# A decoder layer with eight experts: rows kept in SBUF for the shared blocks and the scatter, and routed blocks of two kinds

### What does this kernel compute?

```python
# x: 32 x 128 x 256, ctx: 32 x 128 x 256; 16 heads of 16
x = layernorm(x + self_attention(x))
x = layernorm(x + cross_attention(x, ctx, mask))      # this is x2
logits = x2 @ gate_w.T                                # 4096 tokens, 8 experts
top_w, sel = top_k(softmax(logits), 2)
top_w = top_w / sum(top_w)
y[e] = gelu(x2 @ W1[e] + b1[e]) @ W2[e] + b2[e]       # 256 -> 1024 -> 256
sh = gelu(x2 @ sW1 + sb1) @ sW2 + sb2
x = layernorm(x2 + sum(top_w * y[sel]) + sh)
```

### What was edited?

The first ten shared blocks and all of the scatter now read x2 from SBUF: `x_first` holds tiles 0 to 3 and `x_rest` tiles 4 to 31, loaded once, four tiles to a transfer. The labels are written for all tiles at once. `x_rest` shares its memory with the weights of experts 0 and 1, so the weights are loaded in the order 2 to 7, then 1, then 0; the load of expert 0 waits for the last scatter and stands in the last of the ten shared blocks. The tiles are scattered from 19 up, then 0 to 18. The rows of the experts are laid out as 32 blocks of 256 rows of one expert and 4 blocks in which each tile of 128 rows has an expert of its own. In such a mixed block each up projection is done as two halves of 128 columns, and each Gelu as two of 128 columns; the down projection works by tiles as before.

```diff
 ROWS_OF = TILES * P
-BLOCKS = (TOP * TOKENS + EXPERTS * (ROWS_OF - 1)) // ROWS_OF
-MOST = TOKENS // ROWS_OF
+PAIRED = TOP * TOKENS // ROWS_OF
+MIXED = EXPERTS // TILES
+BLOCKS = PAIRED + MIXED
+ENTRIES = PAIRED + TILES * MIXED
+MOST = TOKENS // P
 SHARED = EXPERTS
 SHARED_BLOCKS = BATCH // TILES
 FIRST_SHARED = 10
 GROUP = 4
 GROUPS = BATCH // GROUP
 HALF = GROUP // 2
-RING = 4
-EARLY = 2
+EARLY = GROUP
+ORDER_OF_SHARED = (0, 1, FIRST_SHARED - 1, *range(2, FIRST_SHARED - 1), *range(FIRST_SHARED, SHARED_BLOCKS))
+SCATTERED_FIRST = TILES * FIRST_SHARED - 1
...
+        x_first = sb("x_first", [P, EARLY, ROW])
         xs = two("xs", [P, TILES, ROW])
-        x2_ring = [sb(f"x2_ring{k}", [P, ROW]) for k in range(RING)]
-        b1_now = two("b1_now", [P, HC])
+        b1_now = two("b1_now", [P, TILES, HC])
...
+        three_experts = sb("three_experts", [P, (PAIRED - 2) // 2], I32)
+
+        scope.append(resident)
+        x_rest = sb("x_rest", [P, BATCH - EARLY, ROW])
+        scope.pop()
+        resident.close()
 
         scope.append(routing)
+        w_all = sb("w_all", [P, EXPERTS, 2, PARTS, MATRIX], F16)
         oh1 = sb("oh1", [P, BATCH, EXPERTS])
...
         steps = sb("steps", [P, EXPERTS, MOST])
-        full = work[:, :, :].rearrange("p b e -> p (b e)")[:, 0:EXPERTS * MOST].rearrange("p (e k) -> p e k", e=EXPERTS)
-        ends = [sb(f"ends{k}", [P, EXPERTS]) for k in range(2)]
-        n_blocks = sb("n_blocks", [P, EXPERTS])
-        block_no = sb("block_no", [P, BLOCKS, EXPERTS])
-        past = sb("past", [P, BLOCKS, EXPERTS])
-        codes = [sb(f"codes{h}", [P, (BLOCKS - 2) // 2]) for h in range(2)]
-
-        w1 = sb("w1", [P, PARTS, EXPERTS, DC, HID], F16)
-        w2 = sb("w2", [P, PARTS, EXPERTS, HC, DIM], F16)
+        full = work[:, :, :].rearrange("p b e -> p (b e)").rearrange("p (e k) -> p e k", e=EXPERTS)
+        ends = [sb(f"ends{k}", [P, 2, EXPERTS]) for k in range(2)]
+        first_row = sb("first_row", [P, EXPERTS])
+        paired_rows = sb("paired_rows", [P, EXPERTS])
+        leap = sb("leap", [P, EXPERTS])
+        block_no = sb("block_no", [P, ENTRIES, EXPERTS])
+        past = scans[:, 0:ENTRIES * EXPERTS].rearrange("p (n e) -> p n e", e=EXPERTS)
+        codes = [sb(f"codes{h}", [P, (PAIRED - 2) // 2]) for h in range(2)]
...
+        def resident_tiles(b, n):
+
+            return x_first[:, b:b + n, :] if b < EARLY else x_rest[:, b - EARLY:b - EARLY + n, :]
...
+        def experts_of(eng, i):
+            if i < PAIRED:
+                return expert_of(eng, i)
+            return [expert_of(eng, PAIRED + TILES * (i - PAIRED) + t) for t in range(TILES)]
...
             def first_phase(i, half, par):
-                static = isinstance(i, int)
-                if not (static and i >= FIRST_SHARED - 2):
-                    load_after(0, i, par)
-                if 1 <= i < FIRST_SHARED - 2:
+                store_before(0, i, par)
+                if i == FIRST_SHARED - 2:
+                    sp.wait_ge(scattered[0], 2 * 16 * (BATCH - SCATTERED_FIRST))
+                    sp.wait_ge(scattered[1], 2 * 16 * SCATTERED_FIRST)
                     for k in range(2):
-                        load_ring(RING * i + k)
-                store_before(0, i, par)
-                if 1 <= i < FIRST_SHARED - 2:
-                    for k in range(2, RING):
-                        load_ring(RING * i + k)
-                if static and i == FIRST_SHARED - 2:
-                    for s in scattered:
-                        sp.wait_ge(s, 2 * 16 * BATCH // RING)
-                    load_after(0, i, par)
-                elif static and i == FIRST_SHARED - 1:
-                    load_after(0, i, par)
+                        load(1, k, k)
...
-                load_tile(k)
+            for g in (1, 4, 5, 6, 7, 2, 3):
+                load_resident(g)
...
-            pool.drain()
+            for b, tiles in ((0, x_first), (EARLY, x_rest)):
+                pool.iota(tiles[:, :, TOKEN], pattern=[[P, BATCH - EARLY if b else EARLY]], base=P * b, channel_multiplier=1,
+                          allow_small_or_imprecise_dtypes=True)
+            pool.drain().then_inc(tokens_set, 1)
             pool.wait_ge(places_ready, 1)
-            for k in range(RING):
-                pool.tensor_copy(x2_ring[k][:, DIM:], labels[:, k, :]).then_inc(first_labelled, 1)
-            pool.wait_ge(first_labelled, RING)
-            for b in range(BATCH):
-                g = b % RING
-                pool.wait_ge(ring_loaded[g], 16 * (b // RING) + 16)
-                if b >= RING:
-                    pool.wait_ge(labelled, b - RING + 1)
-                for place in (place1, place2):
-                    pool.indirect_dma_start(xs_rows, bass.IndirectOffsetOnAxis(place[:, b:b + 1], 0), x2_ring[g][:, :], None
-                                            ).then_inc(scattered[g], 16)
+            for late, tiles in enumerate((range(SCATTERED_FIRST, BATCH), range(SCATTERED_FIRST))):
+                for b in tiles:
+                    pool.wait_ge(tiles_in[b // GROUP], 16)
+                    for place in (place1, place2):
+                        pool.indirect_dma_start(xs_rows, bass.IndirectOffsetOnAxis(place[:, b:b + 1], 0), resident_tiles(b, 1)[:, 0, :],
+                                                None).then_inc(scattered[late], 16)
 
...
             def load_expert(e):
-                for w, loaded, of in ((w1, w1_in, w_parts[0]), (w2, w2_in, w_parts[1])):
-                    act.dma_start(w[:, :, bass.ds(e, 1)].rearrange("p a e c f -> p a (e c f)"), of[:, :, bass.ds(e * MATRIX, MATRIX)]
-                                  ).then_inc(loaded, 16)
-
-            def label(b):
-
-                g = b % RING
-                act.wait_ge(scattered[g], 2 * 16 * (b // RING))
-                act.activation(x2_ring[g][:, DIM:], labels[:, b, :], ACT.Copy).then_inc(labelled, 1)
-
-            EXPERTS_FIRST = 2
-            LABELS_FROM = 2
+                for k, loaded in enumerate((w1_in, w2_in)):
+                    act.dma_start(w_all[:, e, k], w_parts[k][:, :, bass.ds(e * MATRIX, MATRIX)]).then_inc(loaded, 16)
+
+            EXPERTS_OF = {0: 2, 1: 3, 2: 4, 3: 5, 4: 6, 5: 7, 6: 1, FIRST_SHARED - 1: 0}
...
-                    a = act.activation(hid[b % 2][:, at, :], up_psum[:, b, at * ROWS_OF:(at + 1) * ROWS_OF], ACT.Gelu,
-                                       bias=b1_now[par][:, m:m + 1], scale=unscale[:, 0:1])
+                    for t in range(TILES if mixed else 1):
+                        rows = slice(t * P, (t + 1) * P if mixed else ROWS_OF)
+                        a = act.activation(hid[b % 2][:, at, rows], up_psum[:, b, at * ROWS_OF:(at + 1) * ROWS_OF][:, rows], ACT.Gelu,
+                                           bias=b1_now[par][:, t, m:m + 1], scale=unscale[:, 0:1])
                 a.then_inc(hid_ready, 1)
...
-                        for e in range(EXPERTS_FIRST):
-                            load_expert(e)
                     if part == 0 and i == 1:
                         act.wait_ge(gap_ready, 1)
                         act.activation(weight2[:, :], top2[:, :], ACT.Exp).then_inc(gap_exp, 1)
-                    if part == 0 and 1 <= i <= EXPERTS - EXPERTS_FIRST:
-                        load_expert(EXPERTS_FIRST + i - 1)
-                    if part == 0 and i == LABELS_FROM:
-                        act.wait_ge(places_ready, 1)
-                    hidden(q, par, 0)
+                    mixed = part == 1 and isinstance(i, int) and i >= PAIRED
+                    hidden(q, par, 0, mixed)
                     if not (part == 2 and i == count - 1):
                         x_high(q + 1, 1 - par)
                     for b in range(1, BANKS):
-                        hidden(q, par, b)
-                        if part == 0 and LABELS_FROM <= i < LABELS_FROM + BATCH // RING - 1:
-                            for k in range(RING)[b - 1:b if b < BANKS - 1 else RING]:
-                                label((i - LABELS_FROM + 1) * RING + k)
+                        hidden(q, par, b, mixed)
+                        if part == 0 and i in EXPERTS_OF and b == (1 if i else 2):
+                            e = EXPERTS_OF[i]
+                            if e < 2:
+
+                                act.wait_ge(scattered[1 - e], 2 * 16 * (BATCH - SCATTERED_FIRST if e == 1 else SCATTERED_FIRST))
+                                act.wait_ge(xsT_ps, FIRST_SHARED if e == 0 else 3)
+                                act.wait_ge(x_biased_ready, FIRST_SHARED if e == 0 else 3)
+                            load_expert(e)
                     if part == 2 and i >= 3:
...
+                dve.tensor_scalar(ends[end][:, 0, :], ends[end][:, 0, :], float(PAIRED), None, ALU.min)
+                dve.drain()
+                dve.scalar_tensor_tensor(out=ends[end][:, 1, :], in0=ends[end][:, 0, :], scalar=float(-TILES), in1=ends[end][:, 1, :],
+                                         op0=ALU.mult, op1=ALU.add)
```

(134 more changed lines are left out.)

44 lines of the change are left out of this document (17 added, 27 removed).

### What does the profiler show before the change?

How to read it: one execution, slowest core, us unless ns; L and a number is a source line. 1 busy time by engine, 2 the same in 40 slices (tenths; PEclk the granted TensorE clock), 3 DMA queues, 4 the chain that set the end, 5 groups by cost and what they waited for, 6 DMA issues and landing times.

```text
span 1406.1 us, 33088 instructions
## 1 busy us (share of the span) xinstructions
PE 1206.8 (86%) x11200; PEld 992.9 (71%) x11201; DVE 973.4 (69%) x2123; ACT 685.7 (49%) x1601; POOL 473.9 (34%) x440
## 2 busy tenths in 40 slices
PE   4687888999899999999677979999999999999760
PEld 2465667677677667667466868989998989897650
DVE  3889777787887878786485546666666666665766
ACT  1345566667666666666343334444444444443332
POOL 4324344444544445552035531112111111112222
PEclk9899999999999999999899999999999999999985
DMA  5566233443334443340578731111111111111346
GB/s 188 168 176 185 71 109 122 135 138 114 104 122 134 134 134 125 111 127 32 189 254 297 242 117 49 42 52 46 41 44 49 42 46 49 45 40 51 122 158 225
DMA packets 105219, 162.78 MB, mean 116 GB/s; under 512 B 10301, under 2 KB 84542, under 8 KB 104896
## 3 DMA queue, kind: packets, MB, share of 16 engines
q1 hardware_dynamic: 93984, 128.27, 29.5%
q10 hardware_dynamic: 4352, 16.78, 3.3%
q0 software_dynamic: 6816, 16.86, 3.3%
HBM read 102.47 MB, written 61.23 MB: 116 GB/s over the span
## 4 chain that ended last, share of the span: by engine, by line
PE 46%; issue 19%; POOL 10%; DVE 10%; DMA 7%; ACT 2%; POOLq 2%; DVEq 1%; SPq 1%; ACTq 0%
PE up_psum L1650 16%; PE down_psum L1657 16%; POOL qk_rn L719 5%; DMA w_piece<-W 4%; PE ps_self L1472 2%; PE ps_cross L1472 2%; POOL xs_dram L793 2%; PE ps_scores L1501 2%; PE xT_psum L1634 2%; PE ps_cross L1481 2%; PE ps_scores L1584 2%; DMA xs<-x_dram 2%; DVE piece_max L1160 1%; DMA xs_dram<-x_ring,row_of 1%; PE ps_self L1466 1%
## 5 line engine op out<-in xcount | busy, mean ns | idle before, releaser
L957 ACT ACTIVATE hid<-up_psum,b_now,unscale 128x256 f32<-128x256 f32 x440 | 224.7, 561 | 352.9 <-PE up_psum L1650 318.3
L1650 PE MATMUL up_psum<-xsT,w 128*128 128x256 f16 x1872 | 255.3, 273 | 0.0
L1657 PE MATMUL down_psum<-w,hid_parts 128*128 x1872 | 255.3, 273 | 0.0
L805 POOL DMA_INDIRECT y_dram<-ys,row_of x78 | 78.1, 1002 | 376.4 <-DVE ys L1400 366.2
L1657 PEld LDWEIGHTS down_psum<-w,hid_parts 128*128 128x128 f16 x1872 | 183.2, 98 | 21.2
L1650 PEld LDWEIGHTS up_psum<-xsT,w 128*128 x1872 | 183.2, 98 | 20.8
L1225 DVE TENSOR_SCALAR hid_parts<-hid,scale 128x512 f16<-128x512 f32 x220 | 108.9, 495 | 122.3 <-ACT hid L957 122.1
L719 POOL TENSOR_TENSOR qk_rn<-qk_ss,minus_half 128x32 f32<-128x32 f32 x32 | 175.7, 5490 | 14.1 <-DVE qk_ss L1077 14.1
L1227 DVE SCALAR_TENSOR_TENSOR hid_parts<-hid,scale,hid_parts 128x512 f16<-128x512 f32 x220 | 167.6, 762 | 16.6
L712 POOL TENSOR_TENSOR rstd<-mv,minus_half 128x1 f32<-128x1 f32 x96 | 57.7, 601 | 344.7 <-DVE mv L1025 344.5
L882 ACT ACTIVATE S<-ps_scores,minus_max 128x128 f32<-128x128 f32 x512 | 135.9, 422 | 2.4 <-DVE minus_max L1108 1.7
(11 more groups left out here) (191 smaller groups left out, 1994.5 us busy)
## 6 DMA issues: line engine op xcount, KB each, us to landing
w_piece<-W SPq DMA_DIRECT2D x36, 512.0 KB, 3.8
w_piece<-W SPq DMA_DIRECT2D x48, 384.0 KB, 3.8
w_parts<-w_split SPq DMA_DIRECT2D x48, 384.0 KB, 3.1
w<-w_parts ACTq DMA_DIRECT2D x16, 1024.0 KB, 6.4
xs_dram<-empty SPq DMA_DIRECT2D x12, 903.0 KB, 5.7
xs<-xs_dram SPq DMA_DIRECT2D x39, 258.0 KB, 2.7
y_in<-y_dram SPq DMA_DIRECT2D x16, 512.0 KB, 6.1
x_in<-x SPq DMA_DIRECT2D x32, 128.0 KB, 2.1
```

The lines of the kernel that those rows point to most:

```text
L805: pool.indirect_dma_start(y_rows, bass.IndirectOffsetOnAxis(row_of[:, TILES * i + t:TILES * i + t + 1], 0), ys[par][:, t, :], None, bounds ...
L957: a = act.activation(hid[b % 2][:, at, :], up_psum[:, b, at * ROWS_OF:(at + 1) * ROWS_OF], ACT.Gelu, bias=b1_now[par][:, m:m + 1], scale=u ...
L1650: t = pe.matmul(up_psum[:, b, at:at + ROWS_OF], w1_of(e, a, c, m), xsT[par][:, x, c, :], start=(k == 0), stop=(k == len(products) - 1))
L1657: d = pe.matmul(down_psum[t][:, 0:DIM], hid_parts[par][:, h, m, t * P:(t + 1) * P], w2_of(e, a, m), start=(m == 0 and k == 0), stop=(m == ...
```

### What were the times without the change?

| | |
|---|---|
| median of 3 runs | 1422.04 us (1415.81 to 1424.21) |
| profiled execution | 1407.85 us, span 1406.1 us |
| TensorE busy (matmuls) | 1206.8 us, 86% |
| TensorE weight loads busy | 992.9 us, 71% |
| VectorE busy | 973.4 us, 69% |
| ScalarE busy | 685.7 us, 49% |
| GpSimd busy | 473.9 us, 34% |
| chain that ended last | PE 46%, issue 19%, POOL 10%, DVE 10%, DMA 7% |

### Faster or slower?

The edit saved 3.4% of the run time.

| | before | changed |
|---|---|---|
| median | 1420.65 us (1415.81 to 1424.21, 4 runs) | 1371.88 us (1367.95 to 1373.52, 4 runs) |
| ratio | 1 | 0.9655 (95% interval 0.9618 to 0.9692) |
| profiled execution, span | 1406.1 us | 1366.2 us |
| TensorE busy | 1206.8 us (86%) | 1178.0 us (86%) |
| VectorE, ScalarE, GpSimd busy | 973.4, 685.7, 473.9 us | 956.7, 675.2, 464.2 us |

The change is faster by 48.8 us in the medians and by 39.9 us between the two traces. A second comparison, on another occasion, gave 1410.08 to 1370.1 us, ratio 0.9712 (0.9677 to 0.9746). The changed kernel's median repeats to 2 us, and most of the distance between the two comparisons lies in the kernel before: its traced execution, at 1407.85 us, is faster than each of its four timed runs in the first comparison. What follows explains the 40 us that traces show.

A forecast was written before the change was run, and what follows sets the result against it. TensorE was taken to bound the routed stage, the scatter the stretch ahead of it. Terms -32.5 (blocks), -18 (idle), +4 (VectorE), +3.5 (expert 0) and +6 (mixed blocks) gave -37: 1422 to 1385 us, range 1370 to 1402.

The forecast's parts named there:

- Three fewer: Routed stage: three blocks fewer at 10.85 us each, all on the path that sets the end, give back 32.5 us.
- The forecast for this stretch: Ahead of the routed blocks: 18 us of idle time back, against 4 for VectorE's arithmetic and 3.5 for expert 0's load.
- The scatters: Ahead of the routed stage: with rows and labels resident, 64 scatters in a row need about 81 us, against 105.4.
- the last one's place: End of the scatter: the last scatter lands about 22 us earlier.
- VectorE's longer arithmetic: Before the first scatter, in TensorE's wait: about 8 more dependent steps to compute places, about 4 us.
- The load of expert 0: Begins only halfway through the last shared block; two transfers, maybe 8 us together, leave 3 to 4 us uncovered.
- The idle time given back: TensorE between first scatter issue and 830 us: of 19.4 us idle, 18 expected back.
- the mixed block: Routed stage: 48 up matmuls become 96 of half the columns; with partly shorter weight loads, 6 us in all.
- The possibility that I discounted: Mixed blocks: if a weight load stayed at 98 ns, a block would cost about 4.2 us more, 17 in all.
- attention as it was: Attention stage, before the shared blocks: taken as unchanged, like the tail, with no term in the sum.
- The way to a slower kernel: Scatters take 1.9 us beside expert weights, a mixed block 10 us more: about 1457 us; slower by over 1%: 0.01.

### Why was the prediction right in its range, and which of its steps were not?

The forecast was 37 us less, 1385 us, range 1370 to 1402; measured were 48.8 us less, 1371.88 us, and 40.0 us less, 1370.1 us, in a second comparison. The total was near the second of these because several errors cancelled.

Two causes of like size make the gain. The first is the layout of the routed blocks: 36 in place of 39, as forecast, for they are bound by TensorE at 10.9 us each. Three fewer were put at 32.5 us; with the four mixed blocks run as plain ones, both tiles by the weights of the first tile's expert, the routed stage took 406.5 us against 438.1 before, 31.6 us less. As the mixed form costs 16.2 us of it, 15.4 us are left (422.7 us).

The second cause is that the rows stay in SBUF. TensorE waited for x2 to be loaded for the shared blocks, 18.1 us in four waits, and for the first scattered rows, 8.2 us; the scatters waited 17.8 us for labels and 6.3 us for tiles to be loaded again. Of these, 1.2 us for the scattered rows are left; waits of 9.3 us for VectorE, which the trace before does not show, stand in their place. With the resident rows alone, and 39 plain blocks, the kernel took 1392.67 us, 20.9 less than before, and the stretch from the first shared transpose to the first routed matmul 128.0 us in place of 145.7. How the gain divides between scatters and shared blocks was not tried. The forecast for this stretch was a net 10.5 us; the two traces show 16.1. The steps in it:
- The scatters were expected to need 81 us in a row; they took 81.4 from first to last start, against 105.4. This held, and so did the last one's place, about 22 us earlier: 24.0 us shorter, less the 1.7 us of the next term. (The 105.4 us, which the forecast called the time to the last landing, end at the last start; the landing is 2.5 us behind it.)
- VectorE's longer arithmetic was put at 4 us. The first scatter stands 26.7 us behind the first shared transpose (714.6 against 687.9) where it stood 25.0 us behind it before (719.8 against 694.8): 1.7 us. This term was too large.
- The load of expert 0 was put at 3.5 us uncovered. It is issued at 808.0 us, lands 7.6 us later, and TensorE waits 3.9 us on "issue" ahead of the first routed block. This held, with groups at half the clock (1.28 us in place of 0.66) as an extra.
- The idle time given back was put at 18 us. Idle time of TensorE between first scatter and behind the last fell from 19.4 to 2.1 us, 17.3. This held.

The stretch gained more than these terms say, because TensorE was also busy for less time with the same matmuls. The stretch before, then in the changed kernel (from, to, length, TensorE's busy time and matmuls, its weight loads, VectorE, ScalarE, GpSimd, granted clock, share and GB/s of DMA):

```profile
694.80:840.50 145.70, 116.72 (x962) 100.04 (x963) 85.13 (x185) 52.90 (x122) 68.33 (x75) 0.90 0.68 233
687.90:817.50 129.60, 112.53 (x961) 97.26 (x961) 89.13 (x201) 50.70 (x95) 65.19 (x73) 0.92 0.74 247
```

TensorE was idle for 11.9 us less, about the sum of the terms as measured, and busy for 4.2 us less, at a granted clock of 0.92 in place of 0.90.

The step that failed most is the mixed block. It was put at 1.5 us more than a plain one, 6 us for four; it costs 4.05 us more, 16.2 in all (422.7 us routed stage against 406.5 with plain blocks in its place). The possibility that I discounted had the right size, 17 us, by luck and not by its mechanism. It was that a weight load of 98 ns can't hide under a matmul of 128 columns. The changed kernel shows that it can. From 1150 to 1240 us its weight loads for up projections still take 100 ns each:

```profile
L1682 PEld LDWEIGHTS up_psum<-xsT,w_all 128*128 x468 | 34.7, 100 | 10.9 <-issue 7.9
```

and yet the chain in a mixed block runs so:

```profile
1204.09 0.67 PE up_psum L1682 x12
1204.76 0.65 PE down_psum L1689 x6
1205.42 0.67 PE up_psum L1682 x12
1206.09 0.65 PE down_psum L1689 x6
```

Twelve matmuls of 128 columns take as long as six of 256, 56 ns each. The Trainium skill, in "TensorE: Matmul & The Clock Gate", section "Step-by-step: what each phase is for", says that TensorE pulls weight loads ahead of matmuls in flight; this trace agrees, with twelve loads of about 100 ns and their matmuls in 0.67 us. Part of what the mixed block costs stands between the blocks: up to four reads of an expert's number from SBUF into a register at the start of each. The chain of the changed kernel there:

```profile
1195.35 0.80 PE up_psum L1682 x12
...
1197.74 1.68 issue
1199.42 1.46 PE up_psum L1682 x12
1200.88 1.28 PE down_psum L1689 x6
1202.16 0.84 PE up_psum L1682 x12
```

TensorE stands still for 2.5 us here, and then runs at half its clock for about 3 us (granted clock 0.50 from 1199.42 to 1202.16 us). With each number read once by each engine and kept, two reads at a start in place of four, the routed stage fell by 7.0 us, to 415.7, TensorE's waits in the mixed blocks from 7.5 to 2.4 us, and the clock stayed at 1.00. "DMA: Bandwidth & Descriptors" in the Trainium skill, section "Latency and other measured facts", puts the floor of a `tensor_load` at about 600 ns. If a read of a number is one, four are an estimated 2.4 us; waits of 2.5 and 2.4 us at two starts agree with that, and 1.4 us at a third is less. The other 9.2 us of the 16.2 are waits of 2.4 us and stretches in which a group takes 0.75 to 0.9 us in place of 0.66. The remaining two reads may make those waits, but that was not tried, and what slows the groups stays open; the granted clock in the window was 1.00, so it is not the clock.

The step that was missed altogether is "attention as it was". With fewer blocks there is less memory of routed rows to clear: 774 KB in place of 903 KB in each of twelve attention steps, ahead of a transfer of weights that the step waits for. The attention stage ended 5.2 us earlier in the mean of four traces with the small clearing than in three with the large one, and clearing 1806 KB made the kernel 66 us slower (1436.31 us). In the whole time the small difference is not clear: the changed kernel with the 903 KB of before took 1373.0 us against 1371.88 and 1370.1.

So the terms were -32.5 for the blocks, -10.5 for the stretch ahead of them and +6 for the mixed form, where the traces show about -31.6, -16.1 and +16.2, with -6.9 in the attention stage and -1.5 in the rest: 39.9 us less together. A mixed form put 10 us too low was made up for by gains put too low elsewhere; that is luck. The further 9 us of the first medians (48.8) are in no trace, and the second comparison does not show them; its median of the kernel before was 10.6 us lower, and what raised it the first time stays open.

The way to a slower kernel (scatters of 1.9 us each, mixed blocks 10 us dearer) did not come about: a scatter kept its 0.96 us with the expert weights beside it, and a mixed block cost 4.05 us more.

### What carries over to other kernels?

When a cost is discounted because its mechanism looks unlikely, ask what else in the same place has that size: here, unrolled blocks that each read their own indices into registers stopped TensorE where its matmuls had 128 columns, and not where they had 256. When a label of the profile names a cause, take that cause away or its rival before you believe it. Look for what a change makes smaller elsewhere; here a count of blocks also set the size of a transfer in another stage. And where a stage waits for transfers, count the bytes of any filler traffic ahead of them; here a step paid more than the filler's own landing time.

### What did the runs show of the hardware that was not expected?

- With twice and more the clearing, 1806 KB in place of 774, the transfer landed 3.7 us later (8.5 us median against 4.8; 5.3 in the other trace of the changed kernel), but each attention step took 5.8 us more.
- Register reads cost TensorE nothing visible where matmuls have 256 columns: the kernel with plain blocks in the mixed ones' place reads two at each of those block starts, and its window shows 59.00 of 59 us busy. With 128 columns, starts with four reads waited 1.4, 2.5 and 2.4 us and the same starts with two reads 0, 1.1 and 1.1 us; why the first of them waits less is open.
- After a wait of 2.5 us the granted clock fell to 0.50, one of its two levels (1.2 and 2.4 GHz), and six matmuls took 1.28 us; after the one of 2.4 us it was 0.65 on the mean from 1214.82 to 1219.75 us. After the one of 1.4 us it did not fall (1.00 from 1183.87 to 1187 us), nor with waits of at most 1.1 us (1.00 in the whole window).
- Weight loads of 100 ns each did not hold up matmuls of 128 columns that followed each other every 56 ns, in the groups of twelve that took 0.67 us.
